# Ranking and sending of the expert routing placed between the attention's last units, and expert tiles of 512 rows

## The chip, the cores and the metric

The kernel runs on one core of one Trainium2 chip, as one launch. The metric is the device time of the launch in microseconds, median over several runs. The core has TensorE (PE, matmul; PEld is its weight load), VectorE (DVE), ScalarE (ACT), GpSimd (POOL) and a queue engine (SP) that only issues DMAs. Each engine works its own instructions strictly in the order in which they were issued; semaphores order the engines among each other.

## The reference

16 sequences of 256 tokens with 128 channels pass four layers, each as x + layer(layernorm(x)): a causal attention (A), a feed-forward block F, a state-space mixer (S), and F again with the same weights. F is itself a causal attention with 16 heads and a compressed key-value path, and then a mixture of four experts, of which each token takes one:

```python
logits = x @ gate_w.T + gate_b
top = jnp.argmax(logits, axis=-1)
onehot = jax.nn.one_hot(top, N_EXPERTS, dtype=x.dtype)
h = jax.nn.relu(jnp.einsum('btd,ehd->bteh', x, W1) + b1)
y = jnp.einsum('bteh,edh->bted', h, W2) + b2
return jnp.einsum('bted,bte->btd', y, onehot)
# in F: x = x + mla_attention(rmsnorm(x, norm1_w), ...);  x = x + moe(rmsnorm(x, norm2_w), ...)
```

## The kernel before

The layers run in the order A, F, S, F. All activations stay in SBUF as `X` (and `X1`, F's inner stream), 16 batches of 256 tokens.

**Attention** (`attention`, L925) is a hand-written pipeline. A slot handles 12 positions; a batch passes through five slots, so each slot holds steps of up to five batches, sorted by position (`attention_slot`, L912). Every engine walks the same list and issues its own part. After the 16th batch has entered, four more slots drain the pipeline. Counted from the first of these, batch 12 adds its residual at position 5, batch 13 at 17, batch 14 at 29 and batch 15 at 41; score products `st` and `s` stand at whole positions. Within a position a list of phases sets the order.

**Routing** (first loop of `experts`, L1353) follows the wait for all 16 residuals. It works on 8 units of 512 tokens. A unit's steps are: statistics (VectorE, L1059 and L1063), the inverse root (GpSimd, four small operations, L1071 to L1080), `norm` into a row buffer (VectorE, L1086), `T` (TensorE transposes, L1099), `hT` (ScalarE copy, L1105), `gate` (TensorE, L1112), `route` (VectorE, six small operations, L1124 to L1134), `sums`, `rank` (TensorE, L1157 to L1161: at which row of its expert a token comes), `place` (VectorE, three small operations, L1168 to L1172), `src` (VectorE, L1091: the value to add to, and the token's number beside it) and `send` (GpSimd, four indirect DMAs of 128 rows each, L1181, which write the rows to `rows_dram`, sorted by expert). `ROUTE_ORDER` (L1348) staggers the steps of three neighbouring units. The row buffer `SRC` has two places and lies in the attention's probabilities `PR`; `norm` waits until the send two units earlier has landed. Each expert has a region in `rows_dram`, with `TR` rows of padding ahead of it, written once by SP (`sp_e_pads`).

**The tiles.** From the counts, `dve_e_table` works out, for each of `NTILE` = 19 tiles of `TR` = 256 rows, the first row and the expert. In `TILE_ORDER` (L1350) a tile passes: `load` (SP, L1241, ring of four), `weights` (ScalarE copies the expert's weights), `T` (transposes, L1260), `hT`, `hid` (first product, four matmuls, L1281), `relu` (two quarters on ScalarE, two on VectorE), `y` (bias and second product, L1307 and L1310), `out` (VectorE, L1319) and `send` (GpSimd, indirect DMAs of 128 rows, L1330). A load waits until the send four tiles earlier has landed. `sp_t_back` reads the first layer's result back for the mixer.

Of the kernel before, what the change touches and what calls it, by code (L numbers as in the profile page):

```python
# [43 lines left out]
TR = 256  # L44
# [133 lines left out]
def program(nc, x_in, w, out, layers="AFSF"):  # L178
    with ExitStack() as ctx:
# [72 lines left out]
        b2c = sb("b2c", [3, 3, 2 * C], BF16)  # L252
        RES = k32[2][:, 2 * DH:].rearrange("p (r t c) -> p r t c", r=4, t=2)
        ROWS = PR[:, :, :].rearrange("p a t -> p (a t)")[:, 0:8 * RW]
        SRC = ROWS.rearrange("p (m t c) -> p m t c", m=2, t=4)
        SRC_ID = ROWS.bitcast(U32).rearrange("p (m t c) -> p m t c", m=2, t=4)
        IN = ROWS.rearrange("p (r t c) -> p r t c", r=4, t=2)
        IN_ID = ROWS.bitcast(U32).rearrange("p (r t c) -> p r t c", r=4, t=2)
# [3 lines left out]
        place_u = sb("place_u", [P, 2, 4], U32)  # L262
# [33 lines left out]
        r_sent = [sem(f"r_sent{i}") for i in range(2)]  # L296
        t_in = [sem(f"t_in{i}") for i in range(4)]
        t_sent = [sem(f"t_sent{i}") for i in range(4)]
# [613 lines left out]
        def attention_slot(at):  # L912

            order = []
            for d in range(4, -1, -1):
                b = at(d)
                if b is None:
                    continue
                for tau, phase, step, u in STEPS["A" if b.layer == 0 else "M"]:
                    if tau // UNITS == d:  # L920
                        order.append((tau % UNITS, PHASES.index(phase), step, b, u))
            order.sort(key=lambda e: e[:2])
            return [e[2:] for e in order]

        def attention(eng, part, layer):  # L925
# [3 lines left out]
            def slot(it, c):  # L929
# [6 lines left out]
                for step, b, u in attention_slot(at):  # L936
# [11 lines left out]
            for c in range(NB - 1, NB + (3 if layer == 0 else 4)):  # L948
                slot(None, c)

# [100 lines left out]
        HID_BANKS, T_BANKS, Y_BANKS, RANK_BANK = ((0, 1), (2, 5)), (6, 7), (3, 4), 5  # L1051
# [4 lines left out]
        def dve_e_stats(dve, b):  # L1056
            wait(dve, S["e_rstd"], b.n * 4)
# [7 lines left out]
        def pool_e_rstd(pool, b):  # L1065

            s, v = S["e_rstd"], b.n * 4
            pool.wait_ge(S["e_moments"], v + 4)
            wait(pool, S["e_normed"], v)
# [12 lines left out]
        def dve_e_norm(dve, b):  # L1082
            dve.wait_ge(S["e_rstd"], b.n * 4 + 4)
            wait(dve, r_sent[b.m], b.use * 64)
            for t in range(4):
                dve.tensor_scalar(SRC[:, b.m, t, 0:C], X1[:, e_cols(b, t)], rs[:, 3, t:t + 1], None,  # L1086
                                  ALU.mult).then_inc(S["e_normed"], 1)

        def dve_e_src(dve, b):

            dve.tensor_tensor(SRC[:, b.m, :, C:2 * C], X[:, e_cols(b)].rearrange("p (t c) -> p t c", t=4),  # L1091
                              X1[:, e_cols(b)].rearrange("p (t c) -> p t c", t=4), ALU.add).then_inc(S["r_src"], 1)
            dve.tensor_copy(SRC_ID[:, b.m, :, 2 * C], W["c_ids"][:, b.x * 4:b.x * 4 + 4]).then_inc(S["r_src"], 1)

        def pe_e_T(pe, b):
            pe.wait_ge(S["e_normed"], b.n * 4 + 4)
            wait(pe, S["e_hT"], b.n)
            for t in range(4):
                mm = pe.transpose(bank[6][:, t * P:(t + 1) * P], SRC[:, b.m, t, 0:C], ident[:, :])  # L1099
# [8 lines left out]
        def pe_e_gate(pe, b):  # L1108
            pe.wait_ge(S["e_hT"], b.n + 1)
            wait(pe, S["e_route"], b.n * 6)  # L1110
            for t in range(4):
                mm = pe.matmul(bank[7][:, t * NE:(t + 1) * NE], HT[:, b.m, t * P:(t + 1) * P], W["e_gate"][:, :],  # L1112
# [5 lines left out]
        def dve_e_route(dve, b):  # L1118
# [5 lines left out]
            dve.tensor_tensor(LG[:, :], bank[7][:, 0:16], W["rows"][:, 0:16], ALU.add).then_inc(s, 1)  # L1124
# [25 lines left out]
        def pe_e_rank(pe, b):  # L1150
# [4 lines left out]
            wait(pe, S["r_place"], b.n * 3)  # L1155
            dst, oh = bank[RANK_BANK], OH[:, b.m, :]
# [7 lines left out]
        def dve_e_place(dve, b):  # L1164
# [3 lines left out]
            dve.tensor_tensor(place[:, 0:16], bank[RANK_BANK][:, 0:16], OH[:, b.m, :], ALU.mult).then_inc(s, 1)  # L1168
# [3 lines left out]
            dve.tensor_copy(place_u[:, b.m, :], place[:, 16:20]).then_inc(s, 1)  # L1172

        def pool_e_send(pool, b):
# [5 lines left out]
            for t in range(4):  # L1180
                pool.indirect_dma_start(rows_dram[:, :], bass.IndirectOffsetOnAxis(place_u[:, b.m, t:t + 1], 0),  # L1181
                                        SRC[:, b.m, t, :], None).then_inc(r_sent[b.m], 16)
# [40 lines left out]
        def sp_e_pads(sp, f):  # L1223
            if f > 0:
                return
            for e in range(NE):
                sp.dma_start(rows_dram[e * REGION:e * REGION + TR, :].rearrange("(t p) c -> p t c", p=P),
                             W["c_pad"][:, :].unsqueeze(1).broadcast_to([P, 2, RW])).then_inc(S["r_pads"], 16)

        def sp_t_load(sp, f, j):  # L1230

            n = f * NTILE + j
            if j == 0:
                sp.wait_ge(S["r_table"], (f + 1) * TABLE_STEPS)
                sp.wait_ge(S["r_pads"], 16 * NE)
                for m in range(2):
                    sp.wait_ge(r_sent[m], (f + 1) * NU // 2 * 64)
            wait(sp, t_sent[n % 4], n // 4 * 32)
# [5 lines left out]
        def act_t_weights(act, f, j):  # L1244
# [8 lines left out]
            act.activation(b2c[:, n % 3, :], b2_rows[:, bass.ds(e * 4 * C, 2 * C)], ACT.Copy).then_inc(S["t_w"], 1)  # L1253

        def pe_t_T(pe, f, j):
# [3 lines left out]
            for t in range(2):  # L1259
# [10 lines left out]
        def hid_place(n, i):  # L1270
            return bank[HID_BANKS[n % 2][i // 2]][:, i % 2 * TR:(i % 2 + 1) * TR]

        def pe_t_hid(pe, f, j):
# [4 lines left out]
            wait(pe, S["t_act"], (n - 1) * 2)  # L1278
            wait(pe, S["t_dve"], (n - 1) * 2)
            for i in range(HC):  # L1280
                pe.matmul(hid_place(n, i), WC[n % 3][:, i * P:(i + 1) * P], HT[:, n % 2, 0:TR],  # L1281
                          start=True, stop=True).then_inc(S["t_hid"], 1)

        def act_t_relu(act, f, j):
            n = f * NTILE + j
            act.wait_ge(S["t_hid"], n * HC + 2)
            wait(act, S["t_y"], n - 1)
            for i in (0, 1):
                act.activation(HID[n % 2][:, i, :], hid_place(n, i), ACT.Relu,
                               bias=b1c[:, n % 3, i:i + 1]).then_inc(S["t_act"], 1)  # L1290

        def dve_t_relu(dve, f, j):
            n = f * NTILE + j
            dve.wait_ge(S["t_hid"], n * HC + 4)
            wait(dve, S["t_y"], n - 1)
            for i in (2, 3):
                dve.tensor_scalar(HID[n % 2][:, i, :], hid_place(n, i), b1c[:, n % 3, i:i + 1], 0.0, ALU.add,  # L1297
                                  ALU.max).then_inc(S["t_dve"], 1)

        def pe_t_y(pe, f, j):  # L1300
# [6 lines left out]
            pe.matmul(dst[:, 0:2 * C], ones3[:, :], b2c[:, n % 3, :], start=True, stop=False, skip_group_check=True)  # L1307
            for t in range(2):
# [6 lines left out]
        def dve_t_out(dve, f, j):  # L1315
            n = f * NTILE + j
            dve.wait_ge(S["t_y"], n + 1)
            wait(dve, t_sent[n % 4], n // 4 * 32)
# [737 lines left out]
```

## Time and profile before

| | us |
|---|---|
| median of 3 runs | 1689.04 (1674.64 to 1689.92) |
| profiled execution, its own time | 1690.37 |
| span of the profiled execution | 1688.6 |

| stage | from | to |
|---|---|---|
| first F: last score maximum of batch 14 (position 5 of the drain) | 634.1 | |
| first F: routing | 671.8 | 777.0 |
| first F: tiles, first load to issue of the last send | 777.0 | 897.3 |
| second F: routing | 1457.0 | 1561.5 |
| second F: tiles | 1561.5 | 1683.8 |

The mean granted clock of TensorE over the span is 0.861 of full speed (2.4 GHz); its two levels are 1.2 and 2.4 GHz. In timeline rows, several instructions of one kind in a row are merged into one; the time in brackets is the engine's idle time ahead of it and what ended it. Ends of matmuls are modelled; the distance of starts is the safer reading.

### The profile page before, as it was taken

The page shows a single profiled execution, that of the slowest core. Times are in us where ns is not written, and L with a number is a line of the kernel's source. Part 1 is how long each engine was busy: PE and PEld are TensorE (multiplying, and loading weights), DVE is VectorE, ACT ScalarE, POOL GpSimd, SP SyncE. Part 2 cuts the span into 40 slices and gives each one's busy share as a digit, 9 for nine tenths or more (in the row PEclk, how much of TensorE's full clock was granted, in tenths as well). Part 3 has the DMA queues.
Part 4 walks back from the last instruction along what each step waited for, and adds up shares of the span by engine and source line. Part 5 has one row for each costly group of instructions (what it writes and reads, how often), then busy time and mean ns, then how long its engine had stood idle before and what let it go on. Part 6 is the DMA issues. An engine that isn't in the chain of part 4 may idle for free. (4 is left out here: it accounts for less than half of the span.)

```text
span 1688.6 us, 36699 instructions
## 1 busy us (share of the span) xinstructions
PE 1339.4 (79%) x11318; PEld 984.0 (58%) x11318; DVE 992.8 (59%) x2725; ACT 730.4 (43%) x1638; POOL 499.5 (30%) x1023
## 2 busy tenths in 40 slices
PE   2688899999999997436875889956999999534777
PEld 1355566667777775335664667634777777433665
DVE  1665566678888883332224888846888887233122
ACT  1244455545555554003442666621555555300443
POOL 4111111123333320442332333332333331244133
PEclk7699899999999999556997999975999999755799
DMA  7443444433333221112222000002332322011221
GB/s 212 111 124 106 117 121 114 122 83 90 98 92 99 81 89 45 37 42 66 60 64 56 1 1 0 0 1 81 90 99 83 101 86 74 9 43 50 62 58 50
DMA packets 120004, 123.14 MB, mean 73 GB/s; under 512 B 44470, under 2 KB 100663, under 8 KB 119756
## 3 DMA queue, kind: packets, MB, share of 16 engines
q1 hardware_dynamic: 84796, 101.55, 21.0%
q0 software_dynamic: 5504, 12.63, 2.1%
q10 hardware_dynamic: 29584, 7.47, 2.1%
q8 instruction: 61, 1.00, 0.2%
q14 instruction: 59, 0.48, 0.1%
HBM read 81.58 MB, written 39.62 MB: 72 GB/s over the span
## 5 line engine op out<-in xcount | busy, mean ns | idle before, releaser
L634 ACT ACTIVATE PR<-bank 128x512 f32<-128x512 f32 x576 | 337.2, 595 | 277.4 <-PE bank L736 135.8
L458 DVE TENSOR_REDUCE NM<-bank 128x2 f32<-128x512 f32 x384 | 256.9, 685 | 57.1 <-PE bank L736 54.4
L732 PE MATMUL bank<-w_c_masks,w_c_identb 128*128 128x256 bf16 x768 | 218.7, 285 | 39.2 <-DMA k_tile<-k_dram 33.5
L461 DVE TENSOR_REDUCE NM<-bank 128x4 f32<-128x512 f32 x192 | 132.2, 689 | 67.4 <-PE bank L742 67.2
L800 PE MATMUL bank<-PR,VP 128*32 128x256 f32 (+1 forms) x3072 | 170.3, 341 | 0.0
L739 PE MATMUL bank<-w_c_masks,w_c_identb 128*128 128x512 bf16 x384 | 152.9, 398 | 11.2 <-ACT PR L634 5.4
L736 PE MATMUL bank<-k_tile,q_tile 72*128 72x256 bf16 x768 | 155.9, 286 | 0.0
L736 PE MATMUL bank<-q_tile,k_tile 75*128 75x256 bf16 x768 | 151.7, 280 | 0.0
L539 POOL TENSOR_TENSOR parts<-rest,parts 128x256 bf16<-128x256 f32 x96 | 64.5, 671 | 234.4 <-DVE parts L443 234.4
L800 PEld LDWEIGHTS bank<-PR,VP 128*32 128x32 f32 x3072 | 81.7, 111 | 76.0 <-issue 39.4
L732 PEld LDWEIGHTS bank<-w_c_masks,w_c_identb 128*128 128x128 bf16 x768 | 76.6, 100 | 77.0 <-issue 37.7
L1099 PE MATMUL bank<-w_c_ident,PR 128*128 128x128 f32 x64 | 17.8, 434 | 103.0 <-DVE PR L1086 97.7
L1310 PE MATMUL bank<-k_tile,q_tile 128*128 128x128 f32 x608 | 90.6, 311 | 0.0
L1310 PEld LDWEIGHTS bank<-k_tile,q_tile 128*128 128x128 f32 x608 | 82.5, 218 | 4.8 <-issue 0.4
L1319 DVE TENSOR_TENSOR k_tile<-bank,PR 128x256 f32<-128x256 f32 x38 | 16.1, 425 | 117.5 <-PE bank L1310 117.5
L736 PEld LDWEIGHTS bank<-q_tile,k_tile 75*128 75x128 bf16 x768 | 77.7, 101 | 12.3
L1105 ACT ACTIVATE HT<-bank,w_cols 128x512 f32<-128x512 f32 x16 | 11.0, 687 | 170.1 <-PE bank L1099 162.3
L736 PEld LDWEIGHTS bank<-k_tile,q_tile 72*128 72x128 bf16 x768 | 78.5, 102 | 10.2 <-issue 0.6
L1281 PE MATMUL bank<-HT,k_tile 128*128 128x256 f32 x304 | 82.3, 419 | 2.3 <-ACT HT L1267 2.3
L1251 ACT ACTIVATE k_tile<-w_e_w 128x1024 f32 x38 | 40.2, 1057 | 96.8 <-PE bank L1310 69.2
L742 PEld LDWEIGHTS bank<-k_tile,q_tile 72*128 72x128 bf16 x768 | 62.7, 102 | 29.2 <-issue 5.5
L1297 DVE TENSOR_SCALAR q_tile<-bank,b1c 128x256 f32<-128x256 f32 x76 | 33.3, 480 | 78.1 <-PE bank L1281 78.1
(226 smaller groups left out, 2829.9 us busy)
## 6 DMA issues: line engine op xcount, KB each, us to landing
q_tile<-q_dram SPq DMA_DIRECT2D x96, 288.0 KB
k_tile<-k_dram SPq DMA_DIRECT2D x288, 96.0 KB
PR<-rows_dram SPq DMA_DIRECT2D x38, 257.0 KB, 2.8
q_dram<-parts SPq DMA_DIRECT2D x144, 64.0 KB, 2.0
k_dram<-parts SPq DMA_DIRECT2D x144, 64.0 KB, 2.6
a_dram<-QKVG ACTq DMA_DIRECT2D x16, 384.0 KB, 4.6
RT<-a_dram SPq DMA_DIRECT2D x48, 128.0 KB, 2.6
w_e_w<-e_w SPq DMA_DIRECT2D x1, 2048.0 KB, 8.0
```

The source lines that it names most:

```text
L458: dve.tensor_reduce(NM[:, b.m, h:h + 3:2, 1], src[:, :].rearrange("p (h k) -> p h k", h=2), AX.X, ALU.max, negate=True).then_inc(S["score_ ...
L461: dve.tensor_reduce(NM[:, b.m, head(q, 0):head(q, 0) + 7:2, 0], src[:, :].rearrange("p (h k) -> p h k", h=4), AX.X, ALU.max, negate=True). ...
L539: pool.tensor_tensor(parts[:, op, 2, :], rest[:, op, :], parts[:, op, 1, :], ALU.subtract).then_inc(S["part_lo"], 1)
L634: act.activation(PR[:, u % PR_RING, :], bank[ST_BANK[u % 2]][:, :], ACT.Exp, scale=SCALE).then_inc(S["exps_done"], 1)
L732: pe.matmul(dst[:, :].rearrange("p (h t) -> p h t", h=2)[:, :, full * P:(full + 1) * P], identb[:, :], mask[:, 0:2, :], start=True, stop=F ...
L736: mm = pe.matmul(dst[:, i * T:(i + 1) * T], lhs[:, h, full * P:(full + 1) * P], rhs[:, h, :], start=False, stop=(i == 1), skip_group_check ...
L739: pe.matmul(dst[:, :].rearrange("p (h t) -> p h t", h=4), identb[:, :], mask, start=True, stop=False, skip_group_check=True)
L742: mm = pe.matmul(dst[:, i * P:(i + 1) * P], lhs[:, h, alone * P:(alone + 1) * P], rhs[:, h, alone * P:(alone + 1) * P], start=False, stop= ...
L800: mm = pe.matmul(bank[YACC_BANK][rows, end - cols:end], VP[b.m][:, place:place + V_WIDTH], PR[:, v % PR_RING, at:at + cols], start=(q == 0 ...
L1251: act.activation(WC[n % 3], W["e_w12"][:, bass.ds(e * 2 * DH, 2 * DH)], ACT.Copy).then_inc(S["t_w"], 1)
L1281: pe.matmul(hid_place(n, i), WC[n % 3][:, i * P:(i + 1) * P], HT[:, n % 2, 0:TR], start=True, stop=True).then_inc(S["t_hid"], 1)
L1310: mm = pe.matmul(dst[:, t * C:(t + 1) * C], HID[n % 2][:, i, t * P:(t + 1) * P], WC[n % 3][:, DH + i * P:DH + (i + 1) * P], start=False, s ...
```

## The change

- `TR` is 512: 11 tiles instead of 19. A tile has four transposes, four first products of 512 columns in four banks, 32 instead of 16 matmuls and a wider bias in the second product, four sends instead of two, a load of 514 KB instead of 257 KB, and twice the padding. The ring of loads stays at four, the ring of results goes from four to two (of twice the size). `relu` and `hid` wait quarter by quarter.
- The row buffer is a tile of its own with four places, outside `PR`. A unit's `norm` now waits for the send four units earlier.
- Routing's steps get positions. Unit u begins at position 5 + 5u of the drain, but not ahead of the residuals of its two batches (unit 7: 41.5); `ROUTE_AT` gives the offset of each step. `attention` issues a routing step as soon as its position is reached; what is left when the attention ends is issued by `experts`, ahead of the wait for the residuals. At equal position the lower unit comes first.
- `gate` and `rank` move to other columns of bank 6, with waits to match; some waits for the attention's last norm and value copy are added.

```diff
-TR = 256
+TR = 512
-        RES = k32[2][:, 2 * DH:].rearrange("p (r t c) -> p r t c", r=4, t=2)
-        ROWS = PR[:, :, :].rearrange("p a t -> p (a t)")[:, 0:8 * RW]
+        RES = k32[2][:, 2 * DH:].rearrange("p (r t c) -> p r t c", r=2, t=4)
+        row_tile = sb("row_tile", [P, 16 * RW])
+        ROWS, ROWS_U = row_tile[:, :], row_tile[:, :].bitcast(U32)
...
+        ROUTE_FIRST, ROUTE_UNIT = 5, 5
+        RESID_AT = next(at for at, _, step, _ in STEPS["M"] if step == "project") + 0.5
+        def attention(eng, part, layer, route_part=None):
+            routes = [] if layer == 0 else route_steps()
...
-                for step, b, u in attention_slot(at):
+                for tau, _, step, b, u in attention_slot(at):
+                    while it is None and routes and routes[0][0] <= tau + (c - NB) * UNITS:
+                        _, unit, route_step = routes.pop(0)
+                        route_part(eng, route_step, batch(layer - 1, None, unit, 2, NU))
                     part(eng, "A" if b.layer == 0 else "M", step, b, u)
...
         def dve_e_norm(dve, b):
             dve.wait_ge(S["e_rstd"], b.n * 4 + 4)
-            wait(dve, r_sent[b.m], b.use * 64)
+            wait(dve, r_sent[b.n % 4], b.n // 4 * 64)
...
         def pe_e_T(pe, b):
             pe.wait_ge(S["e_normed"], b.n * 4 + 4)
-            wait(pe, S["e_hT"], b.n)
+            if b.x == 0:
+                pe.wait_ge(S["v_copied"], (b.layer + 2) * NB)
+            wait(pe, S["r_place"], b.n * 3)
...
-                mm = pe.matmul(bank[7][:, t * NE:(t + 1) * NE], HT[:, b.m, t * P:(t + 1) * P], W["e_gate"][:, :],
+                mm = pe.matmul(bank[6][:, t * NE:(t + 1) * NE], HT[:, b.m, t * P:(t + 1) * P], W["e_gate"][:, :],
...
-            wait(sp, t_sent[n % 4], n // 4 * 32)
+            wait(sp, t_sent[n % 2], (n // 2 - 1) * 64)
...
-        ROUTE_ORDER = (("norm", 1), ("T", 1), ("hT", 1), ("route", 2), ("rank", 2), ("gate", 1), ("stats", 0), ("rstd", 0),
-                       ("sums", 2), ("place", 2), ("src", 1), ("send", 2))
-        TILE_ORDER = (("load", -2), ("weights", -1), ("hid", 0), ("relu", 0), ("T", -1), ("hT", -1), ("y", 1), ("out", 1),
+        ROUTE_AT = {"stats": 0, "rstd": 0, "src": 1, "norm": 2, "T": 2, "hT": 2, "gate": 3.5, "route": 3.5, "sums": 3.5,
+                    "rank": 5, "place": 5, "send": 5}
+        def route_steps():
+            steps = []
+            for u in range(NU):
+                begin = max(ROUTE_FIRST + ROUTE_UNIT * u, RESID_AT + UNITS * (2 * u + 1 - NB))
+                steps += [(begin + at, u, step) for step, at in ROUTE_AT.items()]
+            return sorted(steps, key=lambda e: e[:2])
+        TILE_ORDER = (("load", -3), ("weights", -1), ("hid", 0), ("relu", 0), ("T", -1), ("hT", -1), ("y", 1), ("out", 1),
                       ("send", 1))
-        def experts(eng, part, f):
+        def experts(eng, part, f, steps):
             route_part, tile_part, counts, back = part
-            for k in range(NU + 2):
-                for step, d in ROUTE_ORDER:
-                    if 0 <= k - d < NU:
-                        route_part(eng, step, batch(f, None, k - d, 2, NU))
+            for _, u, step in steps:
+                route_part(eng, step, batch(f, None, u, 2, NU))
+            eng.wait_ge(S["resid_added"], (f + 2) * NB)
             counts(eng, f)
```

## Rows read from the trace of the kernel before

**Rows 1.** The page: its first line.

```profile
span 1688.6 us, 36699 instructions
```

**Rows 2.** Busy time by stage: length, each engine (instructions), TensorE's clock, DMA share, GB/s.

```profile
634.74:671.82 37.08, 30.75 (x358) 20.08 (x356) 11.97 (x23) 19.80 (x40) 1.81 (x8) 0.98 0.08 20
671.82:777.03 105.21, 41.62 (x178) 37.61 (x178) 39.34 (x218) 6.95 (x11) 45.21 (x64) 0.50 0.14 51
777.03:897.29 120.26, 92.08 (x513) 76.63 (x513) 24.72 (x57) 48.53 (x111) 36.38 (x38) 0.89 0.22 60
...
1561.52:1683.84 122.32, 95.06 (x513) 78.28 (x513) 24.72 (x57) 49.04 (x111) 36.38 (x38) 0.86 0.21 59
```

**Rows 3.** Timeline of GpSimd, first units of routing: start, us, line, out<-in, idle before.

```profile
673.39 0.20 POOL L1071 TENSOR_TENSOR rs<-mv 128x4 f32<-128x4 f32 x1 [21.82 <-DVE mv L1063]
...
674.58 1.04 POOL L1080 TENSOR_TENSOR rs<-rs,power 128x4 f32<-128x4 f32 x1 [0.18 <-POOL rs L1077]
678.04 0.43 POOL L1071 TENSOR_TENSOR rs<-mv 128x4 f32<-128x4 f32 x1 [2.42 <-DVE mv L1063]
...
688.04 1.24 POOL L1181 DMA_INDIRECT rows_dram<-PR,place_u  x1 [1.77 <-DVE PR L1093]
...
692.11 0.96 POOL L1181 DMA_INDIRECT rows_dram<-PR,place_u  x1 [0.30 <-issue]
```

**Rows 4.** Timeline of VectorE, end of the tail and first unit of routing.

```profile
634.13 0.69 DVE L461 TENSOR_REDUCE NM<-bank 128x4 f32<-128x512 f32 x1 [1.13 <-PE bank L742]
...
671.83 0.87 DVE L1059 BATCH_NORM_STATS2 st<-X 128x6 f32<-128x128 f32 x4
...
675.65 0.88 DVE L1086 TENSOR_SCALAR PR<-X,rs 128x128 f32<-128x128 f32 x4 [2.43 <-POOL rs L1080]
...
677.75 0.66 DVE L1091 TENSOR_TENSOR PR<-X 128x512 f32<-128x512 f32 x1
...
681.32 0.17 DVE L1124 TENSOR_TENSOR LG<-bank,w_rows 128x16 f32<-128x16 f32 x1
...
682.35 0.17 DVE L1134 TENSOR_TENSOR OH<-geq,gmax 128x16 f32<-128x16 f32 x1
...
686.37 0.17 DVE L1168 TENSOR_TENSOR place<-bank,OH 128x16 f32<-128x16 f32 x1 [2.05 <-PE bank L1161]
```

**Rows 5.** Timeline of TensorE, first units of routing.

```profile
676.67 1.09 PE L1099 MATMUL bank<-w_c_ident,PR 128*128 128x128 f32 x4 [5.34 <-DVE PR L1086]
...
678.60 1.87 PE L1112 MATMUL bank<-w_e_gate,HT 128*128 128x4 f32 x8 [0.84 <-ACT HT L1105]
...
684.05 0.58 PE L1157 MATMUL bank<-OH,w_c_upto 128*128 128x16 f32 x2 [1.47 <-DVE OHS L1142]
...
685.75 0.59 PE L1161 MATMUL bank<-OHS,ones 128*128 128x16 f32 x2
```

**Rows 6.** Timeline of TensorE over the tiles, one without a stall, one behind a stall.

```profile
790.21 1.89 PE L1281 MATMUL bank<-HT,k_tile 128*128 128x256 f32 x8
...
791.94 0.38 PE L1260 MATMUL bank<-w_c_ident,PR 128*128 128x128 f32 x2
...
792.46 2.05 PE L1310 MATMUL bank<-k_tile,q_tile 128*128 128x128 f32 x16
...
794.35 1.89 PE L1281 MATMUL bank<-HT,k_tile 128*128 128x256 f32 x8
...
799.57 3.68 PE L1310 MATMUL bank<-k_tile,q_tile 128*128 128x128 f32 x16
```

**Rows 7.** Waits over the first tiles: who waited for whom, us, times, longest.

```profile
PE bank L1260 <- DMA PR<-rows_dram: 31.6, 9, 10.6
```

**Rows 8.** Timeline, from routing's last send to the first tile load.

```profile
773.32 0.96 POOL L1181 DMA_INDIRECT rows_dram<-PR,place_u  x1 [0.30 <-issue]
...
777.03 32.69 SPq L1241 DMA_DIRECT2D PR<-rows_dram  x7
```

**Rows 9.** The page, part 6: a DMA issue, count, KB each, us to landing.

```profile
PR<-rows_dram SPq DMA_DIRECT2D x38, 257.0 KB, 2.8
```

More of the change, by code:

```diff
@@ L295, in program @@
         maxrow_landed = [sem(f"maxrow_landed{i}") for i in range(3)]
-        r_sent = [sem(f"r_sent{i}") for i in range(2)]
+        r_sent = [sem(f"r_sent{i}") for i in range(4)]
         t_in = [sem(f"t_in{i}") for i in range(4)]
-        t_sent = [sem(f"t_sent{i}") for i in range(4)]
+        t_sent = [sem(f"t_sent{i}") for i in range(2)]
         a_written = [sem(f"a_written{i}") for i in range(3)]
@@ L922, in attention_slot @@
             order.sort(key=lambda e: e[:2])
-            return [e[2:] for e in order]
-        def attention(eng, part, layer):
+            return order
+        ROUTE_FIRST, ROUTE_UNIT = 5, 5
+        RESID_AT = next(at for at, _, step, _ in STEPS["M"] if step == "project") + 0.5
+        def attention(eng, part, layer, route_part=None):
+            routes = [] if layer == 0 else route_steps()
             def slot(it, c):
@@ L1056, in dve_e_stats @@
         def dve_e_stats(dve, b):
+            dve.wait_ge(S["resid_added"], (b.layer + 1) * NB + 2 * b.x + 2)
             wait(dve, S["e_rstd"], b.n * 4)
@@ L1068, in pool_e_rstd @@
             pool.wait_ge(S["e_moments"], v + 4)
+            if b.x == 0:
+                pool.wait_ge(S["x_normed"], NB * 2 + (b.layer + 1) * NB * 4)
             wait(pool, S["e_normed"], v)
@@ L1123, in dve_e_route @@
             wait(dve, S["r_rank"], b.n)
-            dve.tensor_tensor(LG[:, :], bank[7][:, 0:16], W["rows"][:, 0:16], ALU.add).then_inc(s, 1)
+            dve.tensor_tensor(LG[:, :], bank[6][:, 0:16], W["rows"][:, 0:16], ALU.add).then_inc(s, 1)
             dve.wait_ge(s, v + 1)
@@ L1171, in dve_e_place @@
             dve.wait_ge(s, v + 2)
-            dve.tensor_copy(place_u[:, b.m, :], place[:, 16:20]).then_inc(s, 1)
+            dve.tensor_copy(place_u[:, b.n % 4, :], place[:, 16:20]).then_inc(s, 1)
         def pool_e_send(pool, b):
@@ L1235, in sp_t_load @@
                 sp.wait_ge(S["r_pads"], 16 * NE)
-                for m in range(2):
-                    sp.wait_ge(r_sent[m], (f + 1) * NU // 2 * 64)
-            wait(sp, t_sent[n % 4], n // 4 * 32)
+                for m in range(4):
+                    sp.wait_ge(r_sent[m], (f + 1) * NU // 4 * 64)
+            wait(sp, t_sent[n % 2], (n // 2 - 1) * 64)
             settle(sp)
@@ L1258, in pe_t_T @@
             wait(pe, S["t_hT"], n - 1)
-            for t in range(2):
+            for t in range(4):
                 mm = pe.transpose(bank[T_BANKS[n % 2]][:, t * P:(t + 1) * P], IN[:, n % 4, t, 0:C], ident[:, :])
@@ L1306, in pe_t_y @@
             dst = bank[Y_BANKS[n % 2]]
-            pe.matmul(dst[:, 0:2 * C], ones3[:, :], b2c[:, n % 3, :], start=True, stop=False, skip_group_check=True)
-            for t in range(2):
+            pe.matmul(dst[:, 0:4 * C], ones3[:, :], b2c[:, n % 3, :], start=True, stop=False, skip_group_check=True)
+            for t in range(4):
                 for i in range(HC):
@@ L1328, in pool_t_send @@
             dst = out if f == last_e and layers[-1] == "F" else x_mid
-            for t in range(2):
+            for t in range(4):
                 pool.indirect_dma_start(dst[:, :], bass.IndirectOffsetOnAxis(IN_ID[:, n % 4, t, 2 * C:], 0),
-                                        RES[:, n % 4, t, :], None, bounds_check=TOKENS - 1,
-                                        oob_is_err=False).then_inc(t_sent[n % 4], 16)
+                                        RES[:, n % 2, t, :], None, bounds_check=TOKENS - 1,
+                                        oob_is_err=False).then_inc(t_sent[n % 2], 16)
         def sp_t_back(sp, f):
             n = (f + 1) * NTILE
-            for r in range(4):
-                sp.wait_ge(t_sent[r], (n - r + 3) // 4 * 32)
+            for r in range(2):
+                sp.wait_ge(t_sent[r], (n - r + 1) // 2 * 64)
             settle(sp)
@@ L1976, in run @@
                 elif kind == "F":
-                    attention(eng, att, f + 1)
-                    eng.wait_ge(S["resid_added"], (f + 2) * NB)
-                    experts(eng, exp, f)
+                    experts(eng, exp, f, attention(eng, att, f + 1, exp[0]))
                     f += 1
```

54 lines of the change are left out of this document (27 added, 27 removed).

## The prediction

> **What bounds the kernel now.** I read the page for the span, then the times of each engine by stage, then the timeline of the first routing and expert stage, then the waits of TensorE. The span is 1688.60 us [rows 1]; the profiled execution took 1690.37 us, so 1.77 us lie around it, and it stands 0.08% above the median of 1689.04 us.
>
> The kernel has two expert layers, and each is four stretches in a row [rows 2]: a tail in which the attention runs dry (37.08 us, TensorE busy 30.75 us at clock 0.98), routing (105.21 us, TensorE busy 41.62 us at clock 0.50), the tiles (120.26 us from the first tile load to the issue of the last send in the first layer, 122.32 us in the second), and a short end. The second layer's routing has the same shape, and I count it as the first's.
>
> Routing is a chain, not a full engine: it handles 8 units in turn. For one unit the reader sees, in the order of the data: the four small operations of the inverse root on GpSimd (673.39 to 675.62, 2.23 us) [rows 3]; the normalising (0.88) [rows 4]; transposes (1.09), gate (1.87) and rank (684.05 to 686.34, 2.29) on TensorE at half clock [rows 5]; six short choices on VectorE (681.32 to 682.52, 1.20) and three for the place, which take 0.6 at the same pitch of 0.2 [rows 4]; and four sends on GpSimd (688.04 to 693.07, 5.03) [rows 3].
>
> The tiles are bound by a ring. A tile without a stall takes 794.35 - 790.21 = 4.14 us of TensorE, back to back [rows 6]; 19 make 78.7 us. TensorE was busy 92.1 us [rows 2], the other 13.4 us being half clock: after a stall the second product took 3.68 us instead of 2.05 [rows 6]. It waited 31.6 us for tile loads, 9 times, 10.6 us of it before the first tile [rows 7], hence 21.0 us in 8 stalls of 2.6 us: load n waits for the send of tile n-4.
>
> **The change, part 1: where routing goes.** Unit u starts at position 5 + 5u of the drain (12 positions to a slot, position 5 being the last score maximum of batch 14, 634.13 [rows 4]), unit 7 at 41.5, behind the last residual. The tail's 36 positions last 37.08 us, so 5 positions are about 5 us, and 30.75/36 = 0.85 us of TensorE each [rows 2]. If routing kept that pace it would be hidden. It can't. At equal position the earlier unit goes first, so GpSimd's queue holds send(u), then rstd(u+1), then send(u+1). rstd(u+1) stands behind four sends; the normalising of u+1 on VectorE waits for it, TensorE's transposes for that, and send(u+1) for the place that comes out at the end. The ring of four row buffers takes away the wait for the landing, but not this loop. Behind the waiting transposes stand the attention's next score products, behind ScalarE's waiting copy its exponentials, behind the normalising VectorE's maxima: attention is drawn into routing's pace.
>
> One round, from the place of one unit to the place of the next: 0.4 to the first send (bounds 0.2, GpSimd's gap between its small operations [rows 3], and 1.1, from the end of the place at 686.97 to 688.04, where a sum on VectorE lies between [rows 3, 4]) + 4.9 sends (5.03 less the slow first one of 1.24 [rows 3]) + 0.3 + 2.23 rstd + 1.05 (normalising and its two semaphores) + transposes + the products of the two positions p+2 and p+3, which stand ahead of the gate and cover ScalarE's copy of 0.84 [rows 5] + gate + 1.4 (six choices and semaphores, over which position p+4 is hidden) + rank + 0.65 place. At full clock, with half the half-clock times on TensorE: 0.4 + 4.9 + 0.3 + 2.23 + 1.05 + 0.55 + 1.7 + 0.94 + 1.4 + 1.15 + 0.65 = 15.3 us. At half clock the TensorE terms double (4.34 more): 19.6 us. Between rank and the next transposes TensorE has two positions of work, 1.7 us, for 9.5 us of waiting (0.65 + 0.4 + 4.9 + 0.3 + 2.23 + 1.05), so it stands idle nearly 8 us in every round, and after a far shorter stall its next 3.68 us were slow [rows 6]; the transposes and the two positions then run at half clock (2.2 more), as that product did, the rest at full: 17.5 us. I take that; 15.3 and 19.6 are the bounds. That is longer than the 105.21/8 = 13.2 us a unit takes now [rows 2], but it starts 37 us earlier and has 7 units.
>
> Unit 0: statistics begin at about 634.1; 1.56 to rstd (671.83 to 673.39) [rows 3, 4], then 2.23 + 1.05 + 0.55 + 1.7 + 0.94 + 1.4 + 1.15 + 0.65 = 9.67, so its place is ready at 645.3. Six rounds of 17.5: place of unit 6 at 750.3. The last residual comes a few us after that. Unit 7, alone and at half clock: 0.4 + 4.9 + 0.3 + 2.23 + 1.05 + 1.09 + 0.84 + 1.87 + 1.4 + 2.29 + 0.65 = 17.0, place at 767.3, its last send issued 0.4 + 3.8 later at 771.5. From the last send's issue to the first load it takes 777.03 - 773.32 = 3.7 [rows 8]: first load at 775.2, against 777.03. So 105 us of routing put into the tail save 1.8 us a layer. At 15.3 a round it is 15 us saved, at 19.6 it is 11 lost. The pads double in size, but are issued right behind the last residual, 20 us ahead of the load that waits for them: nothing. The table (19 columns to 11) runs beside the last sends: nothing. The moved gate and rank banks order what the chain orders anyway, and the new waits for the last batch's norm, the last copy of values and the residuals of a unit's own batches are for things done slots before (unit 7 apart): nothing.
>
> **Part 2: 11 tiles of 512.** Per tile the first product takes 2 x 1.73 (790.21 to 791.94), transposes and bias 2 x 0.52, the second product 2 x 1.89 (792.46 to 794.35) [rows 6]: 8.3, less some fixed time, 8.15 us. 11 tiles: 89.7 us, 11 more than now, as 5632 rows are computed for 4864. Against that: the half clock is paid once, over the first half of the first tile (4 us); the first load is twice 257 KB, which now takes 2.8 us [rows 9]; I take 4.2, bounds 2.8 and 5.6. Stalls: now from the end of tile n-4 to the transposes of n it takes a tile (4.14) + 1.73 + 2.6 = 8.5 us; two more sends (1.26 each, by the pitch in [rows 3]) and the longer load make 12.4; a new tile and its first product give 8.15 + 3.46 = 11.6. So 0.8 in every second of the last seven loads, 3.2 us in all; I take the clock to hold over them. Of the 120.26 - 92.1 = 28.2 us without TensorE now, 21.0 are stalls and 2.8 the first load; 4.4 remain for the first copies and for what follows the last product; two more sends in the last tile and a backlog of about 1 us from the tile before make that 8.1. Sum 89.7 + 4 + 4.2 + 3.2 + 8.1 = 109.2 us, that is 11.1 and 13.1 less than 120.26 and 122.32 [rows 2]: 24.2 for both. With a load of 2.8 it is 4.6 us better per layer, with 5.6 it is 7 worse.
>
> **Sum.** 1690.37 - 2 x 1.8 - 24.2 = 1662.6; at the level of the median 1661.
>
> **A rule beside this.** VectorE's sum of two 512-column operands (677.75 to 678.41) overlapped the first small GpSimd operation, which took 0.43 us at 678.04 and 0.20 at 673.39 [rows 3, 4]. The Trainium skill, "SBUF — State Buffer", section "Who interferes with whom", says that a VectorE instruction with two SBUF inputs keeps GpSimd from reading SBUF while it runs, and the trace agrees with that 0.43. The changed order puts this sum of unit u+1 right beside the sends of unit u. By the row it costs 0.2 us a round, by the rule at most the sum's own 0.66: 7 x 0.66 x 2 = 9 us, 1670 instead of 1661, inside the forecast's own range.
>
> **Rivals.**
> *Full clock throughout* (20%): the attention's products keep TensorE fast in the rounds, as in the tail now (0.98 [rows 2]). Round 15.3: 2 x 15 + 24.2 = 54 less, 1635. Against it: nearly 8 us of idleness a round.
> *Half clock throughout* (17%): routing has 0.50 over its whole length [rows 2]. Round 19.6: 2 x 10.8 later, 24.2 saved: 1686, no change. Against it: at that pace TensorE is busy two thirds of a round. The Trainium skill, "TensorE: Matmul & The Clock Gate", section "HAM oscillation — how this bites in real kernels", describes a kernel that starts every round slow after waiting for data in it; by that this case, or the forecast, holds.
> *Routing does vanish in the tail* (4%): GpSimd is no bound. Then the tail, ending at 671.8, grows by TensorE's 7 x 2.64 us, and unit 7 follows (1.56 + 2.23 + 1.05 + 1.09 + 0.84 + 1.87 + 1.4 + 2.29 + 0.65 + 0.4 + 3.8 + 3.7 = 20.9): first load at 711.2, 66 us saved a layer, 1533. The order of the queue speaks against it.
> *The sends grow, slower than before* (9%): in the rounds VectorE also runs maxima, statistics and sums beside GpSimd. If 0.96 us a send becomes 1.92, a round costs 3.8 more, 7 rounds and 2 layers 54 us: 1715. It decides from 2.0 us a round (no gain), and from 3.2 on it is over 1% slower. The 0.43 speaks for it; that sends beside VectorE's work now stay at 0.96 [rows 3] speaks against.
>
> **Chances.** The forecast has 50%, its own range 1645 to 1680 (a round 1 us shorter or longer is 12 us in all, the load -9 to +14). The range leaves out the two outer cases and the outer third of each clock case: 1630 to 1697. About 1% is what a measurement of this kernel can tell from no change. Faster by over 1% (below 1672): four fifths of the forecast, the full clock, the vanishing: 0.62. Same: the rest of the forecast, the half clock, a little of the last: 0.31. Slower: 0.07.
>
> **What would show it.** First sends of successive units 17 to 18 us apart (15.3 or 19.6 for the clock cases) with rstd right behind the fourth send; TensorE idle some 8 us ahead of each unit's transposes, with a granted clock of 0.6 to 0.8 over the rounds; the last residual some 80 us later than now, and unit 7 alone behind it for 20 us; sends at 0.96. Tiles 8.2 to 9 us apart, waits for loads under 2 us, first load to last send 105 to 115 us. The prediction is wrong if rounds are under 14 or over 21 us, or if tiles wait for something other than TensorE.

## The result, and the profile after

The changed kernel takes 1673.82 us against 1683.16 us, medians of 20 runs each: ratio 0.9942, 95% interval 0.9919 to 0.9964, some 10 us less. That is within 1%; the forecast was 1661 us, 28 us less. The three runs shown ahead of the prediction had a median of 1689.04 us, and with more runs the kernel before stands at 1683: the forecast's starting level was 6 us too high, which hides a part of its miss of 18 us in the change itself.

The profiled execution after took 1676.07 us; its page begins with

```profile
span 1674.3 us, 36124 instructions
```

The same columns as [rows 2], after. The first window of each layer runs from the residual of batch 12, with which the tail begins in [rows 2] too, to the first send of unit 0, the second from there to the first send of unit 6; then come the tiles, from the first load to the issue of the last send.

```profile
628.63:642.69 14.06, 10.47 (x78) 7.15 (x80) 7.67 (x30) 3.79 (x7) 2.77 (x7) 0.77 0.14 42
642.69:756.57 113.88, 70.86 (x436) 51.08 (x429) 34.87 (x162) 21.55 (x40) 34.98 (x53) 0.53 0.08 29
1411.87:1428.00 16.13, 13.19 (x78) 9.21 (x80) 7.58 (x29) 3.83 (x7) 2.77 (x8) 0.58 0.12 35
1428.00:1534.62 106.62, 59.87 (x436) 43.37 (x433) 35.07 (x162) 21.34 (x40) 35.13 (x53) 0.63 0.09 31
...
781.59:890.60 109.01, 92.80 (x495) 62.58 (x495) 24.14 (x33) 37.24 (x63) 42.28 (x43) 0.94 0.24 73
1559.79:1668.40 108.61, 92.99 (x495) 62.61 (x495) 24.13 (x33) 37.24 (x63) 42.29 (x44) 0.94 0.24 74
```

Where the time went, profile against profile. The second layer of before is read at the same places: residual of batch 12 at 1420.46, first load at 1561.52.

| stretch | before, us | after, us | difference |
|---|---|---|---|
| start to residual of batch 12, layer 1 (unchanged code) | 634.74 | 628.63 | -6.1 |
| to the first tile load | 142.29 | 152.96 | +10.7 |
| to the last send's issue | 120.26 | 109.01 | -11.3 |
| to residual of batch 12, layer 2 (unchanged code) | 523.17 | 521.26 | -1.9 |
| to the first tile load | 141.06 | 147.92 | +6.9 |
| to the last send's issue | 122.32 | 108.61 | -13.7 |
| rest of the execution's time | 6.53 | 7.67 | +1.1 |

The tiles gave 25 us. The woven routing took 17.6 back. The 8 us in unchanged code are one execution against another: the run with 20 products below, whose code is the same up to that place, reaches the residual of batch 12 at 635.79. The profile of before was a long one of its kind.

One round, GpSimd, from the first send of unit 1 to that of unit 2 in the first layer (columns as in [rows 3]):

```profile
663.25 1.09 POOL L1194 DMA_INDIRECT rows_dram<-row_tile,place_u  x1 [13.26 <-DVE place_u L1185]
...
667.17 0.96 POOL L1194 DMA_INDIRECT rows_dram<-row_tile,place_u  x1 [0.30 <-issue]
668.16 0.21 POOL L1083 TENSOR_TENSOR rs<-mv 128x4 f32<-128x4 f32 x1
...
669.35 1.04 POOL L1092 TENSOR_TENSOR rs<-rs,power 128x4 f32<-128x4 f32 x1 [0.18 <-POOL rs L1089]
...
683.27 1.12 POOL L1194 DMA_INDIRECT rows_dram<-row_tile,place_u  x1 [6.94 <-DVE place_u L1185]
```

The inverse root of the next unit begins 0.03 us behind the fourth send, and GpSimd then waits for that unit's place. TensorE in the same round; [rows 5] show the same steps before:

```profile
671.36 1.11 PE L1114 MATMUL bank<-w_c_ident,row_tile 128*128 128x128 f32 x4 [4.17 <-DVE row_tile L1098]
...
675.36 1.71 PE L1126 MATMUL bank<-w_e_gate,HT 128*128 128x4 f32 x8
...
677.97 1.51 PE L801 MATMUL bank<-PR,VP 128*32 128x256 f32 x16
679.41 0.61 PE L1170 MATMUL bank<-OH,w_c_upto 128*128 128x16 f32 x2
679.86 1.42 PE L1172 MATMUL bank<-OH,ones 128*128 128x12 f32 x6
681.14 0.59 PE L1174 MATMUL bank<-OHS,ones 128*128 128x16 f32 x2
```

Transposes 1.11, gate 1.71, rank 0.61 + 1.42 + 0.59: half clock or nearly so from end to end of the round, as in routing before. The waits of the first layer's rounds show who stands behind whom:

```profile
POOL rows_dram L1194 <- DVE place_u L1185: 64.9, 6, 13.3
...
PE bank L1114 <- DVE row_tile L1098: 41.0, 6, 9.6
DVE row_tile L1098 <- POOL rs L1092: 32.5, 6, 6.1
```

The tiles, TensorE (for [rows 6]), and the load and the pads on the page (for [rows 9]):

```profile
803.24 3.60 PE L1293 MATMUL bank<-HT,k_tile 128*128 128x512 f32 x8
806.68 0.60 PE L1273 MATMUL bank<-w_c_ident,row_tile 128*128 128x128 f32 x4
807.52 3.84 PE L1322 MATMUL bank<-k_tile,q_tile 128*128 128x128 f32 x32
811.20 3.60 PE L1293 MATMUL bank<-HT,k_tile 128*128 128x512 f32 x8
815.98 0.65 PE L1273 MATMUL bank<-w_c_ident,row_tile 128*128 128x128 f32 x4 [1.19 <-DMA row_tile<-rows_dram]
```

```profile
row_tile<-rows_dram SPq DMA_DIRECT2D x22, 514.0 KB, 3.9
...
rows_dram<-w_c_pad SPq DMA_DIRECT2D x4, 514.0 KB, 6.5
```

A tile without a stall is 811.20 - 803.24 = 7.96 us; the five stalls behind the first load are 0.4 to 1.2 us long, 4.1 us in all, and this one doesn't cost the clock (the second product behind it, at 816.88, takes 3.84 us again).

### The profile page after: what moved, and what is told of

It reads as the page before. It is cut to its first block and busy times, and to the rows that moved or that the text cites. A ratio compares the mean times of both kernels' runs of the same rounds, so it can differ in the third digit from the quotient of the medians.

```text
span 1674.3 us, 36124 instructions
## 1 busy us (share of the span) xinstructions
PE 1354.1 (81%) x11282; PEld 955.2 (57%) x11282; DVE 992.1 (59%) x2677; ACT 709.1 (42%) x1542; POOL 513.5 (31%) x1035
## 5 line engine op out<-in xcount | busy, mean ns | idle before, releaser
L733 PE MATMUL bank<-w_c_masks,w_c_identb 128*128 128x256 bf16 x768 | 223.7, 291 | 36.6 <-DMA k_tile<-k_dram 31.6
L801 PE MATMUL bank<-PR,VP 128*32 128x256 f32 (+1 forms) x3072 | 181.3, 358 | 0.0
L740 PE MATMUL bank<-w_c_masks,w_c_identb 128*128 128x512 bf16 x384 | 157.5, 410 | 10.5 <-DVE NM L459 5.4
L737 PE MATMUL bank<-q_tile,k_tile 75*128 75x256 bf16 x768 | 157.4, 288 | 0.0
L1194 POOL DMA_INDIRECT rows_dram<-row_tile,place_u x64 | 64.8, 1013 | 179.4 <-DVE place_u L1185 154.5
L1114 PE MATMUL bank<-w_c_ident,row_tile 128*128 128x128 f32 x64 | 17.4, 425 | 104.5 <-DVE row_tile L1098 104.5
L1293 PE MATMUL bank<-HT,k_tile 128*128 128x512 f32 x176 | 85.4, 631 | 3.1 <-ACT HT L1280 3.1
L737 PEld LDWEIGHTS bank<-q_tile,k_tile 75*128 75x128 bf16 x768 | 79.4, 103 | 13.9
L1322 PE MATMUL bank<-k_tile,q_tile 128*128 128x128 f32 x704 | 84.4, 278 | 0.0
L743 PEld LDWEIGHTS bank<-q_tile,k_tile 75*128 75x128 bf16 x768 | 64.2, 104 | 29.5 <-issue 6.9
L743 PE MATMUL bank<-q_tile,k_tile 75*128 75x128 bf16 x768 | 80.7, 231 | 0.0
L743 PE MATMUL bank<-k_tile,q_tile 72*128 72x128 bf16 x768 | 79.1, 228 | 0.0
```

The costliest lines, as they stand in the source:

```text
L733: pe.matmul(dst[:, :].rearrange("p (h t) -> p h t", h=2)[:, :, full * P:(full + 1) * P], identb[:, :], mask[:, 0:2, :], start=True, stop=F ...
L737: mm = pe.matmul(dst[:, i * T:(i + 1) * T], lhs[:, h, full * P:(full + 1) * P], rhs[:, h, :], start=False, stop=(i == 1), skip_group_check ...
L740: pe.matmul(dst[:, :].rearrange("p (h t) -> p h t", h=4), identb[:, :], mask, start=True, stop=False, skip_group_check=True)
L743: mm = pe.matmul(dst[:, i * P:(i + 1) * P], lhs[:, h, alone * P:(alone + 1) * P], rhs[:, h, alone * P:(alone + 1) * P], start=False, stop= ...
L801: mm = pe.matmul(bank[YACC_BANK][rows, end - cols:end], VP[b.m][:, place:place + V_WIDTH], PR[:, v % PR_RING, at:at + cols], start=(q == 0 ...
L1322: mm = pe.matmul(dst[:, t * C:(t + 1) * C], HID[n % 2][:, i, t * P:(t + 1) * P], WC[n % 3][:, DH + i * P:DH + (i + 1) * P], start=False, s ...
```

## The experiments

All ratios are against the kernel before, run on the same chip. My theory after the result: the tiles gave what was forecast, and the weave takes it back because a round is a chain through GpSimd's queue whose TensorE part runs at half clock. The rivals: the tiles gave less, the clock alone, TensorE's own work.

**The two halves of the change.** Tiles alone puts routing back behind the attention, with the order and banks of before; the tiles and the row buffer stay as changed:

```diff
-    begin = max(ROUTE_FIRST + ROUTE_UNIT * u, RESID_AT + UNITS * (2 * u + 1 - NB))
-    steps += [(begin + at, u, step) for step, at in ROUTE_AT.items()]
+    steps += [(1000 + u + d + i / 100, u, step) for i, (step, d) in enumerate(ROUTE_ORDER)]
```

> The changed kernel with routing put back behind the attention in the order and with the banks of the kernel before; 512-row tiles and the own ring of four row buffers stay. My theory: the weave makes routing's end about 8 us a layer later than it was, the tiles save 11 and 13 us a layer; so tiles alone take 1683 - 24 = 1659 us, faster than the changed kernel (1674) by some 15 us, and from first tile load to the issue of the last send it is 109 us as in the changed kernel. Rival (the weave gains its 1.8 us a layer as forecast, and the tiles give only some 6 us over both layers once the whole is counted): 1677 us, slower than the changed kernel.

Measured: 1596.61 us, ratio 0.9482 (0.9455 to 0.9510): 86 us less than before, where I expected 24. From first load to last send it was 846.14 - 737.12 = 109.0 us, as in the changed kernel, so the rest came from routing: 73.12 us where it had been 105.21 [rows 2]. GpSimd in it:

```profile
687.63 1.10 POOL L1196 DMA_INDIRECT rows_dram<-row_tile,place_u  x1 [0.20 <-issue]
...
691.56 0.96 POOL L1196 DMA_INDIRECT rows_dram<-row_tile,place_u  x1 [0.30 <-issue]
692.55 0.55 POOL L1083 TENSOR_TENSOR rs<-mv 128x4 f32<-128x4 f32 x1
...
694.08 1.04 POOL L1092 TENSOR_TENSOR rs<-rs,power 128x4 f32<-128x4 f32 x1 [0.18 <-POOL rs L1089]
695.32 1.10 POOL L1196 DMA_INDIRECT rows_dram<-row_tile,place_u  x1 [0.20 <-issue]
```

7.69 us a unit with hardly a gap. Neither of my two accounts had this: the row buffers, not the tiles, were the larger gain to be had, and the weave costs 77 us on top of them, not 15.

The weave alone: the same routing and row buffer with 19 tiles of 256 rows (TR = 256, the tile functions and their order as before).

> The other half of the change alone: routing put between the attention's last units with the own ring of four row buffers, tiles of 256 rows in 19 as in the kernel before. Theory (rounds of 19 us make the first tile load 6 to 10 us later in each layer than before): 1683 + 12 to 20 = 1695 to 1703 us, 19 us rounds as in the changed kernel. Rival (the weave saves its 1.8 us a layer as forecast): 1679 us. Sum of this and of tiles alone against before should be the change's -10 us if the two parts don't act on each other.

Measured: 1696.22 us, ratio 1.0076 (1.0051 to 1.0101), 14 us more: with 256-row tiles the weave makes the kernel 0.8% slower. The rounds of the profiled execution, at 1683.47 us the shortest of eight, were 17.8 and 17.7 us on average in the two layers, not the expected 19; those of the longer executions weren't seen.

**Which part of the 86 us is whose.** Tiles alone with two of the four row buffers in use:

```diff
-  wait(dve, r_sent[b.n % 4], b.n // 4 * 64)
+  wait(dve, r_sent[b.n % 2], b.n // 2 * 64)
   (and SRC, place_u and the first load's wait likewise)
```

> Tiles alone once more, but with two row buffers in use instead of four, as the kernel before has them: 512-row tiles are then the only difference that counts. Theory (tiles give 11 and 13 us, the other 62 us of the run with tiles alone come from the two added row buffers): 1683 - 24 = 1659 us, first sends of units 11 to 13 us apart as before instead of 7.7. Rival (the tiles, or the buffer that is no longer shared with the attention's exponentials, give it all): 1597 us and 7.7 us apart.

Measured: 1657.95 us, ratio 0.9845 (0.9808 to 0.9882); first sends 13.1, 12.5, 12.8, 12.5, 12.8, 12.5 us apart. The waits of its first routing have a row, VectorE waiting for the sends to land, that tiles alone doesn't have with four buffers:

```profile
DVE row_tile L1098 <- DMA rows_dram<-row_tile,place_u: 42.5, 6, 7.6
```

The other way round, the kernel before with four row buffers and nothing else (buffer, semaphores and place_u of the change; routing's place and order, and 256-row tiles, as before).

> The kernel before with nothing but four row buffers of its own instead of two shared with the exponentials: routing where it was, tiles of 256 rows. Theory (routing there waits for the landing of the sends of unit u-2 into the same buffer): first sends of units 7.7 us apart instead of 12 to 13, 31 us less a layer, 1621 us. Rival (the gain of the run with tiles alone needs the tiles too): 1670 to 1685 us.

Measured: 1623.79 us, ratio 0.9636 (0.9599 to 0.9673), first sends 7.5 to 7.7 us apart. So the tiles are worth 1.5% and the buffers 3.6%; 0.9845 x 0.9636 = 0.9487 is tiles alone (0.9482): within these intervals the two don't act on each other. And in the weave, two buffers instead of four (the same edit in the changed kernel):

> The changed kernel with two row buffers in use instead of four. Theory (in rounds of 18 us a buffer has landed long before unit u+2 needs it, since the landing takes 3 us; so the weave makes the buffers worthless): 1674 us, within 4 us of the changed kernel, rounds 17 to 19 us. Rival (the buffers gain in the weave too): 1690 us or more.

Measured: 1679.56 us, ratio 0.9978 (0.9944 to 1.0012), 6 us above the changed kernel, with overlapping intervals; rounds 17.2 to 18.9 in its profile, a short execution of 1667.85 us. The buffers that gain 3.6% behind the attention are worth 0.4% in the weave (0.9978 against 0.9942), and that isn't clear of the noise.

**Queue or clock.** Rank, place and sends of a unit a tenth of a position later. On GpSimd the inverse root of the next unit then stands ahead of the sends, on VectorE its statistics ahead of the place, and on TensorE the rank behind the attention's products of that position:

```diff
-  "rank": 5, "place": 5, "send": 5}
+  "rank": 5.1, "place": 5.1, "send": 5.1}
```

> The changed kernel with rank, place and send of unit u one tenth of a position later, so that statistics and inverse root of unit u+1 stand ahead of the sends of unit u on every engine; nothing else is changed. Theory 'queue': the round is a chain through GpSimd's queue, send(u) then rstd(u+1). Out of the chain fall 4.9 (sends) + 0.4 + 2.23 (rstd) + 1.05 (norm); what is left at half clock is transposes 1.1 + two positions of attention 3.4 + gate 1.9 + choices 1.4 + rank 2.3 + place 0.7 = 11 us a round, TensorE (82 us busy over the woven stretch at half clock) becomes the bound, first sends 11 to 13 us apart instead of 19: 40 to 55 us less a layer, 1565 to 1595 us. Theory 'half clock on TensorE sets the round' (its work at half clock, not the queue): first sends stay 18 to 19 us apart, 1670 to 1676 us.

Measured: 1608.87 us, ratio 0.9564 (0.9530 to 0.9599), 14 us above the range of the theory; first sends in the first layer 15.6, 10.6, 13.2, 13.0, 10.8, 11.5 us apart, mean 12.5, within it. GpSimd's rows of one round:

```profile
669.83 0.20 POOL L1083 TENSOR_TENSOR rs<-mv 128x4 f32<-128x4 f32 x1 [1.78 <-DVE mv L1073]
...
671.01 1.04 POOL L1092 TENSOR_TENSOR rs<-rs,power 128x4 f32<-128x4 f32 x1 [0.18 <-POOL rs L1089]
672.25 1.11 POOL L1194 DMA_INDIRECT rows_dram<-row_tile,place_u  x1 [0.20 <-issue]
...
681.86 0.19 POOL L1083 TENSOR_TENSOR rs<-mv 128x4 f32<-128x4 f32 x1 [4.71 <-DVE mv L1073]
```

The order of these steps is worth some 65 us (0.9564 against 0.9942), while the clock in the rounds was still 0.57 in the first layer and 0.63 in the second: the queue, with the inverse root behind the sends, is what made the round long. The edit turns the order on VectorE along with that on GpSimd, as the inverse root needs the statistics, so the share of each isn't parted. The kernel is still slower than tiles alone. An estimate of why: a round of 12.5 holds five positions of attention, 5 x 37.08/36 = 5.2 us in the tail of before [rows 2], so a unit costs 7.3 us net in the weave against 7.7 behind the attention, and unit 7 stands alone for 17 us.

The clock by itself: products that nobody reads, ahead of the transposes of units 1 to 7 and of the wait for the normalised rows, so that TensorE idles less there.

```diff
+  for _ in range(14 if b.x else 0):
+      pe.matmul(bank[6][:, :]..., identb[:, :], masks("M", 0), start=True, stop=True, ...)
   pe.wait_ge(S["e_normed"], b.n * 4 + 4)
```

> The changed kernel with 14 more products of 512 columns (a constant mask, into the bank that the transposes overwrite) on TensorE ahead of the transposes of units 1 to 7, where it now idles 4 to 10 us for the normalised rows; they add work whose result nobody reads. Theory 'the idle time ahead of the transposes costs the clock, and the clock costs what the forecast had too small': the granted clock in the rounds rises from 0.56 to over 0.8, transposes take 0.55 instead of 1.1, rank 1.2 instead of 2.3, rounds fall from 19.0 to 15.5 to 16.5 us, 35 to 50 us less over both layers: 1625 to 1640 us. Rival 'the clock is low for another reason, or the added work takes the room': clock stays at 0.5 to 0.6, rounds 19 to 21 us, 1674 to 1700 us.

Measured: 1664.14 us, ratio 0.9893 (0.9855 to 0.9931). The clock rose to 0.73 and 0.75, rounds fell to 17.2 and 17.4 us: the right direction, but 10 us in all against the changed kernel, not 35 to 50, and the two intervals overlap. With 20 products, and 6 ahead of unit 0's:

> The changed kernel with products that nobody reads ahead of the transposes, 20 for units 1 to 7 (14 before) and 6 for unit 0 (none before). Theory (what the forecast had too small is TensorE's share of unit 0 and of the rounds, which ran at half clock): the granted clock in the rounds goes to 0.85 or more, rounds come to 15.3 to 16.3 us instead of 17.2 with 14 products, and unit 0's first send comes 11 to 12 us behind the residual of the third last but one batch instead of 14 to 16: 1635 to 1645 us. Rival (the drops in the rounds don't come from this wait, so more products only take room where the clock is low): 1664 us or more.

Measured: 1651.92 us, ratio 0.9812 (0.9756 to 0.9868), clear of the changed kernel's 0.9942 (0.9919 to 0.9964), between the theory's range and the rival's. The windows of unit 0 and of the rounds, for both layers, and three rows of TensorE from a round in which the routing steps ran at full clock:

```profile
635.79:647.66 11.87, 9.57 (x96) 6.42 (x94) 7.67 (x30) 3.72 (x7) 2.77 (x8) 0.97 0.18 49
647.66:746.00 98.34, 80.66 (x548) 49.94 (x541) 34.73 (x162) 21.19 (x40) 34.97 (x53) 0.83 0.09 33
1401.39:1413.10 11.71, 9.35 (x84) 6.40 (x86) 7.45 (x29) 3.72 (x7) 2.77 (x8) 0.93 0.11 33
1413.10:1514.58 101.48, 83.60 (x556) 51.68 (x549) 34.95 (x162) 21.13 (x40) 35.12 (x52) 0.80 0.09 32
```

```profile
679.51 6.97 PE L1113 MATMUL bank<-w_c_masks,w_c_identb 128*128 128x512 bf16 x20
688.11 0.66 PE L1117 MATMUL bank<-w_c_ident,row_tile 128*128 128x128 f32 x4 [1.63 <-DVE row_tile L1098]
...
690.26 0.95 PE L1129 MATMUL bank<-w_e_gate,HT 128*128 128x4 f32 x8
```

Unit 0's first send came 11.9 and 11.7 us behind the residual of batch 12 instead of 14.1 and 16.1, rounds were 98.34/6 = 16.4 and 101.48/6 = 16.9 us, the cleanest 15.4 and 14.7. The first load came 134.6 and 138.0 us behind that residual, earlier than in the kernel before (142.29 and 141.06). In the second layer the rounds that end with units 3 and 4 still took 18.9 and 18.0. Ahead of unit 3's transposes stood:

```profile
1444.43 4.49 PE L1113 MATMUL bank<-w_c_masks,w_c_identb 128*128 128x512 bf16 x20
1453.42 1.11 PE L1117 MATMUL bank<-w_c_ident,row_tile 128*128 128x128 f32 x4 [4.50 <-DVE row_tile L1098]
```

Here the products ran fast from the first on, were done in 4.49 us instead of the 6.97 above, and left TensorE idle for 4.50 us instead of 1.63; the transposes behind that idle time ran at half clock. In this run the transposes of three units were slow, all behind 3.7 to 4.5 us of idle time, and those of the others fast, behind 0.7 to 2.7; with 14 products 3.3 to 3.9 us went either way. A fixed number of products thus fills least where the clock is best. Why unit 4's round was slow, with fast transposes, isn't shown.

**A version that beats both.** In tiles alone GpSimd is the bound (7.69 us a unit: sends and inverse root), while it is idle in the tail. So only statistics and inverse root of units 0 to 6 are put there, with small buffers of their own:

```diff
+ e_st, e_mv, e_rs = sb("e_st", [P, 4, 6]), sb("e_mv", [P, NB // 2, 4, 2]), sb("e_rs", [P, NB // 2, 4, 4])
- steps += [(1000 + u + d + i / 100, u, step) for ...]
+ steps += [(5 + 4 * u + i / 100 if step in ("stats", "rstd") and u < NU - 1
+            else 1000 + u + d + i / 100, u, step) for ...]
```

> Tiles alone (routing behind the attention, four row buffers) with only the statistics and the inverse roots of units 0 to 6 put between the attention's last units, each unit with its own small buffers for them; the rest of routing stays behind the attention. Theory (GpSimd bounds routing there: 7.69 us a unit is four sends at 1.26 and an inverse root of 2.23 with a gap; it is idle in the tail): 5.1 to 5.4 us a unit, 11 to 15 us less a layer with unit 0's earlier start, 1567 to 1575 us. Rival (another engine is right behind GpSimd: TensorE has 5.3 us a unit at half clock, and the chain through three engines is longer): 7 to 7.7 us a unit, 1585 to 1597 us.

Measured: 1567.78 us, ratio 0.9307 (0.9268 to 0.9345), the fastest of all. Two neighbouring units on GpSimd:

```profile
688.55 0.96 POOL L1198 DMA_INDIRECT rows_dram<-row_tile,place_u  x1 [0.88 <-DVE row_tile L1100]
...
692.34 0.96 POOL L1198 DMA_INDIRECT rows_dram<-row_tile,place_u  x1 [0.30 <-issue]
...
694.18 1.02 POOL L1198 DMA_INDIRECT rows_dram<-row_tile,place_u  x1 [0.88 <-DVE row_tile L1100]
```

5.4 to 5.7 us a unit over the first four rounds, 4.8 of it sends.

## Why the prediction was right or wrong

**The loop: right.** Inverse root of unit u+1 behind the sends of unit u, TensorE waiting for the normalised rows, attention drawn into routing's pace: so the trace shows it, and putting the inverse root ahead of the sends (0.9564) shows that this order sets the round.

**The part that failed: which of TensorE's terms run at half clock.** The forecast put unit 0's transposes, gate and rank at full clock ("9.67, so its place is ready at 645.3") and in the rounds "the transposes and the two positions at half clock, the rest at full: 17.5". Measured against it:

| term, us | forecast | layer 1 | layer 2 |
|---|---|---|---|
| residual of batch 12 to first send of unit 0 | 11.0 | 14.06 | 16.13 |
| six rounds, mean | 17.5 | 18.98 | 17.77 |
| unit 7, first send behind that of unit 6 | 17.0 | 17.43 | 17.42 |
| its first send to the first load | 7.5 | 7.59 | 7.75 |
| sum, to the first load | 140.5 | 152.96 | 147.92 |

That is 12.5 and 7.4 us of lateness, where the whole expected gain was 1.8 a layer; 8.2 us of the two are unit 0's, 10.5 the rounds'. The terms of a round, as means over the six:

| term, us | forecast | layer 1 | layer 2 |
|---|---|---|---|
| place to first send | 0.4 | 0.92 | 0.92 |
| four sends, gap to the next inverse root | 5.2 | 4.94 | 4.96 |
| inverse root and normalising, to the transposes | 3.28 | 3.21 | 3.20 |
| transposes and two positions, to the gate | 4.5 | 3.79 | 3.68 |
| gate, to the choices | 0.94 | 1.68 | 1.29 |
| choices, to the rank | 1.4 | 1.60 | 1.42 |
| rank, to the place | 1.15 | 2.27 | 1.71 |
| place | 0.65 | 0.58 | 0.59 |

Gate and rank, forecast at full clock with 2.1 us together, took 3.95 and 3.0. In the first layer the clock was 0.53, with 1.7 to 1.9 us for the gate in five of the six rounds; that is nearly the rival "half clock throughout" (19.6). In the second layer the first four rounds were the forecast's mixture (0.99 to 1.09 us for the gate), the last two at half clock. That the mean there is within 2% of 17.5 is partly luck: the two positions were priced too high, as in the last two rounds the attention had less left to do (2.2 to 2.5 us from transposes to gate, against 3.8 to 5.3 before), and the start of the sends too low.

Unit 0 was 3 and 5 us late, and the forecast had allowed for no half clock in it at all. In the first layer its transposes were still at full clock (0.66 us), but the products behind them were not; from transposes to gate it took 4.5 and 5.6 us instead of 2.25, and its rank 1.9 and 2.3 instead of 1.15 (granted clock 0.77 and 0.58).

That the clock makes most of the lateness, and not another term, is what filling TensorE's idle time shows: unit 0's first send at 11.9 and 11.7, rounds at 16.4 and 16.9, 22 us off the time although TensorE had more to do. The Trainium skill, "TensorE: Matmul & The Clock Gate", section "HAM oscillation — how this bites in real kernels", describes work that starts slow again after each wait for data; the granted clock of 0.53 and 0.63 agrees, and so does 0.83 and 0.80 with the wait filled.

**The tiles: right.** 109.01 and 108.61 us against 109.2; tile 7.96 (8.15, so eleven take 2 us less than reckoned), load 3.9 (4.2), stalls 4.1 us in all (3.2), clock 0.94. With two row buffers the tiles alone give 24 to 26 us (medians; ratio 0.9845), the forecast 24.2.

**The rivals.** Full clock throughout and vanishing didn't happen. The sends didn't grow: 0.96 each, 1.1 for the first of four. VectorE's sum beside GpSimd cost a small operation of unit 0 0.4 us at 1412.36 (0.65 instead of 0.23) and one of unit 0's sends, at 1429.43, 0.3 (1.24 instead of 0.96); in the rounds behind it the four sends kept to 4.88 to 4.91. The Trainium skill, "SBUF — State Buffer", section "Who interferes with whom", says that a VectorE instruction with two SBUF inputs contends with a GpSimd instruction that reads SBUF. The trace agrees for the small operation, and stays below the 0.66 us a round that the forecast's estimate allowed. The pads were issued from 757.78 on and landed 3.7 to 8.6 us later, ahead of the load at 781.59: nothing, as forecast.

**What the forecast passed over.** It noted that four row buffers take away the wait for the landing, and went on, as this is not what bounds the woven round. It never asked what the buffers would do to routing where it stood: there that wait was the bound, as a row of the kernel before shows for its first routing, and taking it away alone is worth 3.6%, six times what the whole change gained.

```profile
DVE PR L1086 <- DMA rows_dram<-PR,place_u: 42.3, 6, 7.4
```

## What to carry to other kernels

Before moving a serial stage under other work, take away what it waits for where it stands, and price that alone: a second pair of buffers was worth some 60 us here, and the weave used it up. In a weave, the order in each engine's queue is the schedule: a short step on which three engines wait must not stand behind long sends of the unit before. And a stage that leaves TensorE idle in every round can drag the work it is mixed with down towards half clock (granted 0.53 and 0.63 here): cost all TensorE terms of such a round at the slow level unless a row shows otherwise.

## What was not expected of the hardware

A send that had to wait for its unit's place from VectorE started 0.92 us after the place ended, in units 1 to 7 of both layers of the changed kernel, and 0.90 us after it for the two units of the fastest one shown above (the rows name L1100 for those two waits, but its own rows end long before or later; the place is the last thing that the send needs). Small operations on the same engine start 0.2 us after their release, and a send with nothing to wait for 0.2 to 0.3 after the instruction before it. Why was not tried.

The granted clock of the same round in the same program differed between the two layers of one execution (from unit 2's first send to unit 3's, in the run with 20 products: 0.83 and 15.4 us in the first layer, 0.69 and 18.9 in the second; from unit 1's to unit 2's, in the changed kernel: 0.59 and 20.0, 0.76 and 17.0), so a forecast at either level has some 3 us of doubt in a round that no row of before could settle.
